# Result fetches from load 66 on, early writes on SyncE, and one chunk's sums on GpSimd in a fused attention and expert kernel

## The chip, the cores and the metric

The kernel runs on one core of a Trainium2 chip. The metric is the device time in microseconds of one execution, lower is better. Before the change the median of three runs is 244.75 us (243.41 to 244.93). A difference of about 1% is what a measurement of this kernel can tell from no change.

## What is computed

Two residual blocks on `x` of shape (4, 1024, 128), float32: causal attention, then a top-2 mixture of eight experts. Cut to what matters here:

```python
x = x + attention(layernorm(x))              # 16 heads folded into one 128x128 form, causal
h = layernorm(x)                             # 4096 tokens of 128 values
scores = softmax(h @ gate_w.T)               # 8 experts
top_scores, sel = top_k(scores, 2)
x_sorted = h[order]                          # the 8192 choices, grouped by expert
y = (silu(x_sorted @ w1[e]) * (x_sorted @ w3[e])) @ w2[e]
out = x + scatter_add(y * score)             # each token gets the sum of its two choices
```

## The kernel before

**Stages.** Up to about 120 us the kernel does the attention and sorts the tokens' rows by expert into a table in device memory (`expert_rows`, `xs` in the code). The rest, in which the change lies, is the expert stage. It works through NT = 71 tiles of 128 rows, tile 0 to tile 70, at one step for each tile.

**One step t.** SyncE (queue SP) loads the tile's rows into one of eight slots of `xt` (`load`, L358; the slot's turn comes when VectorE has copied the places out of it, `ycol_rdy`, L366). TensorE turns the tile four steps ahead (L732), multiplies by w1 and w3 (L714) and by w2 for the tile three steps back (L736). ScalarE copies weights (L851) and applies silu (L856). VectorE multiplies the halves (`gated`, L1192), copies the turned tile out (L1183) with its places (`keep_places`, L1175), and weights the result of the tile three steps back into `ysb` (L1187). GpSimd scatters `ysb` to the table of results in device memory (`choice_rows`, `yb` in the code) by an indirect DMA (`store`, L503 to L512). Only tiles 0 to 63 are stored. The last seven are added by matmuls with 0/1 matrices into two PSUM banks (`sow`, L652; `clear`, L645; the matrices are `picks`, L1204).

**Results.** The 4096 tokens are divided into eight chunks of four token tiles, chunk c = 0 to 7 (CHUNKS, L86). For a chunk, SP fetches the table rows of first and of second choices, two DMAs of 128 x 512 float32 into one of four slots of `yf`, which lies in XX (`fetch`, L394); a fetch waits until the slot's last chunk has been added (`sum1`). VectorE adds both to X (`add_choice`, L1336, k = 0 and 1), and then the chunk is written to `out` (`write`, L399), in one piece for chunk 0 and two for the others. A piece is half a chunk or a whole one (`pieces`, L92). A stored row is only safe to fetch once all the stores that may hold it have landed (`y_out`). Chunks 0 to 4 (N_EARLY = 5) need tiles 0 to 47, chunks 5 to 7 need tiles 0 to 63, and chunk 7 also gets the sown sums (L1371).

**Orders.** Each queue's order is written out by hand. On SP: loads; after load 62 the wait for 48 stores (L408) and fetch 0; fetches 1 to 4 after loads 64, 66, 68 and 70 (FETCH_AT, L88); the wait for 64 stores (L417); fetches 5 to 7; the writes of chunks 0 to 4; one last piece of chunk 7 once `sum2` says so (L423). On VectorE the adds of chunk 0 to 4 stand in the steps that ADD_AT (L89) names: k = 0 in the step itself, k = 1 in the next, so that each of the steps 56 to 59 and 61 to 66 has one add. The adds of chunks 5, 6 and 7 stand behind the three closing `out_pair`s, two behind each (L1364 to L1367). On ScalarE's queue stand the writes of chunks 5 and 6 and the other last piece of chunk 7 (L917 to L923). GpSimd has nothing behind its last store.

Of the kernel before, what the change touches and what calls it, by code (L numbers as in the profile page):

```python
# [23 lines left out]
B, S, D = 4, 1024, 128  # L24
E, H, K = 8, 256, 2
# [28 lines left out]
NT = MOST_TILES  # L54
# [24 lines left out]
LEAD, LAG = 4, 3  # L79
# [4 lines left out]
NF = N_TILES // FIN  # L84
ZF = 4
CHUNKS = [(0, 2), (4, 4), (6, 4), (12, 4), (14, 4), (20, 4), (22, 4), (28, 2)]  # L86
N_EARLY, N_LATER = 5, 7
FETCH_AT = [62, 64, 66, 68, 70]  # L88
ADD_AT = [56, 58, 61, 63, 65]  # L89


def pieces(c):  # L92

    a, apart = CHUNKS[c]
    return [(a, FIN)] if apart == 2 and c < NF - 1 else [(a, 2), (a + apart, 2)]
# [13 lines left out]
def build(nc, x, w_q, w_k, w_v, w_o, gate_w, w1, w2, w3, out):  # L109
    f32, bf16 = mybir.dt.float32, mybir.dt.bfloat16  # L110
    i32, u32 = mybir.dt.int32, mybir.dt.uint32
    ALU, ACT, AX = mybir.AluOpType, mybir.ActivationFunctionType, mybir.AxisListType
# [6 lines left out]
    with ctx:  # L119
        def sb(name, shape, dt=f32):  # L120
            return ctx.enter_context(nc.sbuf_tensor(name, shape, dt))
# [4 lines left out]
        def sem(name):  # L126
            return ctx.enter_context(nc.semaphore(name))


        X = sb("X", [P, N_TILES, VG])  # L130
# [67 lines left out]
        yf = XX[:, 0:ZF * K * FIN, :].rearrange("p (z k i) d -> p z k i d", z=ZF, k=K)  # L198
# [35 lines left out]
        Wt_rdy, y_rdy = sem("Wt_rdy"), sem("y_rdy")  # L234
        y_zero, low_rdy, lowf_rdy, pick_rdy, sown_mm = (
            sem("y_zero"), sem("low_rdy"), sem("lowf_rdy"), sem("pick_rdy"), sem("sown_mm"))
        sum2 = sem("sum2")
        assert NF - N_EARLY == LAG
        yf_in = [sem(f"yf_in{j}") for j in range(ZF)]
        sum0, sum1, out_done = sem("sum0"), sem("sum1"), sem("out_done")  # L240
# [9 lines left out]
        def blocks(u):  # L250

            return token_tile(u) % QT + 1
# [5 lines left out]
        def chunks(u):  # L258

            return sum(-(-blocks(v) // 4) for v in range(u))  # L260

        def token_tile(u):

            return ORDER[u]
# [36 lines left out]
        LAST = NF - 1  # L301
# [11 lines left out]
        def pair_bank(t):  # L313

            if t < LANES:
                return PAIR[t]
            return PAIR[LANES - RING + t % RING] if t < LAST_TURN else (t - LAST_TURN) % 2
# [12 lines left out]
        def _(sp):  # L330
# [27 lines left out]
            def load(m, pads=(), between=False):  # L358
                _, firsts = nc.values_load_multi_w_load_instructions(
                    row0[0:1, ds(m * LANES, LANES)], engines=[sp.engine], min_val=0, max_val=XS_ROWS - P,  # L360
                    skip_runtime_bounds_check_because=IN_RANGE)
                for j, r in enumerate(firsts):
                    if isinstance(m, int) and m * LANES + j >= NT:
                        break
                    if not isinstance(m, int) or m >= 1:
                        sp.wait_ge(ycol_rdy, m * LANES + j - LANES + 1)  # L366
                    sp.dma_start(xt[:, j, :], xs[ds(r, P), :]).then_inc(xt_in[j], 16)
                    for e in range(j, len(pads), LANES):
                        sp.dma_start(xs[ds(pads[e], P), :], padrows[:, e, :]).then_inc(padded, 16)
                    if between:  # L370
                        after_load(m * LANES + j)
# [22 lines left out]
            def fetch(c):  # L394
                wait(sp, sum1, c - ZF + 1)
                for k in range(K):
                    sp.dma_start(yf[:, c % ZF, k, :, :], yv[:, k, c, :, :]).then_inc(yf_in[c % ZF], 16)

            def write(c):  # L399
                sp.wait_ge(sum1, c + 1)  # L400
                for n, z in pieces(c):
                    sp.dma_start(ov[:, n:n + z, :], X[:, n:n + z, 0:D]).then_inc(out_done, 16)

            def after_load(t):

                if t == FETCH_AT[0]:
                    for q in range(OUT_LANES):
                        sp.wait_ge(y_out[q], 16 * len(range(q, NT0 + NEAR, OUT_LANES)))  # L408
                if t in FETCH_AT:
                    fetch(FETCH_AT.index(t))  # L410

            with sp.Fori(M0, FETCH_AT[0] // LANES) as m:
                load(m)
            for m in range(FETCH_AT[0] // LANES, M_TILES):
                load(m, between=True)
            for q in range(OUT_LANES):
                sp.wait_ge(y_out[q], 16 * len(range(q, LATER, OUT_LANES)))  # L417
            for c in range(N_EARLY, NF):
                fetch(c)
            for c in range(N_EARLY):  # L420
                write(c)

            sp.wait_ge(sum2, 1)  # L423
            n, z = pieces(LAST)[0]
# [5 lines left out]
        def _(pool):  # L430
# [72 lines left out]
            def store(r, q):  # L503

                pool.wait_ge(y_rdy, r * OUT_LANES + q + 1)
                if not isinstance(r, int):
                    pool.sem_inc(held, 1)
                    pool.wait_ge(pair_mm, r * OUT_LANES + q + 2 + LAG)
                    pool.sem_inc(held, 1)
                nc.gpsimd.indirect_dma_start(  # L510
                    yb, bass.IndirectOffsetOnAxis(ap=ycol[:, q, 0:1].bitcast(u32), axis=0),
                    ysb[:, q, :], None).then_inc(y_out[q], 16)  # L512
# [52 lines left out]
            with pool.Fori(NT0 // OUT_LANES, (NT - 1) // OUT_LANES) as r:  # L565
                for q in range(OUT_LANES):
                    store(r, q)


        @block.tensor  # L570
        def _(pe):
# [168 lines left out]
            def weights_of(m):  # L740

                _, w = nc.values_load_multi_w_load_instructions(
                    wcol[0:1, ds(m * LANES, LIST0 + LANES)], engines=[pe.engine], min_val=0,
                    max_val=(E - 1) * WIDE, skip_runtime_bounds_check_because=IN_RANGE)
                return w
# [62 lines left out]
        def _(act):  # L808
# [106 lines left out]
                silu(M_TILES - 1, j)  # L915

            for c in range(N_EARLY, N_LATER):  # L917
                act.wait_ge(sum1, c + 1)
                for n, z in pieces(c):
                    act.dma_start(ov[:, n:n + z, :], X[:, n:n + z, 0:D]).then_inc(out_done, 16)  # L920
            act.wait_ge(sum2, 2)
            n, z = pieces(LAST)[1]
# [4 lines left out]
        def _(dve):  # L927
            v = nc.vector
# [242 lines left out]
            def keep_places(r, q):  # L1171

                if not isinstance(r, int) or r >= 1:
                    dve.wait_ge(y_out[q], 16 * r)
                v.tensor_copy(ycol[:, q, :], xt[:, q % LANES, COL_DEST:COL_W + 1]).then_inc(ycol_rdy, 1)  # L1175

            def out_pair(r, q):

                t = r * OUT_LANES + q
                b = bank[pair_bank(t if isinstance(r, int) else OUT_LANES + q % RING)]  # L1180
                dve.wait_ge(pair_mm, t + 1)
                if not isinstance(r, int) or t < LAST_TURN:
                    v.tensor_copy(xT[:, (q + LEAD) % RING, :], b[:, 0:P]).then_inc(xT_rdy, 1)  # L1183
                    keep_places(r + (q + LEAD) // OUT_LANES, (q + LEAD) % OUT_LANES)
                if not isinstance(r, int) or t >= LAG:
                    n = (q - LAG) % OUT_LANES
                    v.tensor_scalar(ysb[:, n, :], b[:, P:P + D], ycol[:, n, 1:2], None, ALU.mult).then_inc(y_rdy, 1)  # L1187
# [143 lines left out]
            for j in range(4, LANES):  # L1331
                tile_step(0, j)

            pairs = X[:, :, 0:D].rearrange("p (n t) d -> p n t d", t=2)

            def add_choice(c, k):  # L1336

                a, apart = CHUNKS[c]
                Xc = pairs[:, a // 2:a // 2 + apart // 2 + 1:apart // 2, :, :]
                if k == 0:  # L1340
                    dve.wait_ge(yf_in[c % ZF], 16 * K * (c // ZF + 1))
                else:
                    dve.wait_ge(sum0, c + 1)
                v.tensor_tensor(Xc, Xc, yf[:, c % ZF, k, :, :].rearrange("p (n t) d -> p n t d", t=2),  # L1344
                                ALU.add).then_inc([sum0, sum1][k], 1)

            for t in range(LANES, OUT_LANES + LAG):
                tile_step(0, t)
# [5 lines left out]
            for t in range(NT0 + NEAR + LAG, NT):  # L1354
                tile_step(t // OUT_LANES, t % OUT_LANES)
                for k in range(K):
                    if t - k in ADD_AT:
                        add_choice(ADD_AT.index(t - k), k)
                if t == NT - LEAD - 1:
# [3 lines left out]
                        picks(STORED + 2 * (t - NT + LEAD) + n)  # L1363
            for t in range(NT - LAG, NT):  # L1364
                out_pair(*divmod(t + LAG, OUT_LANES))
                for k in range(K):
                    add_choice(N_EARLY + t - (NT - LAG), k)  # L1367
            for h, (n, z) in enumerate(pieces(LAST)):
                dve.wait_ge(sum1, NF)
                dve.wait_ge(sown_mm, h + 1)  # L1370
                v.tensor_tensor(X[:, n:n + z, 0:D], X[:, n:n + z, 0:D],  # L1371
                                ACC[h][:, 0:z * D].rearrange("p (n d) -> p n d", d=D),
                                ALU.add).then_inc(sum2, 1)
# [22 lines left out]
```

## Time and profile before

| what | value |
|---|---|
| median of three runs | 244.75 us |
| the profiled execution | 245.64 us |
| its span, first to last instruction | 243.9 us |
| TensorE matmul busy | 230.4 us, 94% |
| VectorE busy | 185.2 us, 76% |
| GpSimd busy | 162.5 us, 67% |
| ScalarE busy | 146.9 us, 60% |
| DMA over the span | 28.89 MB, mean 118 GB/s |

The profile is of one execution. The profiled execution took 1.74 us more than its span, and 0.89 us more than the median of the three runs. Engine names: PE is TensorE, DVE VectorE, ACT ScalarE, POOL GpSimd, SP SyncE; a name with q behind it is that engine's queue or sequencer. Matmuls are pipelined, so that a busy PE is not one at its peak; the spans on POOL are rough.

### The profile page before, as it was taken

How to read it: one execution, taken by the hardware profiler on the slowest of the kernel's cores; microseconds unless marked ns; L12 is line 12 of the kernel's file. 1: busy time of each engine (PE TensorE's matmuls, PEld its weight loads, DVE VectorE, ACT ScalarE, POOL GpSimd, SP SyncE). 2: the span in 40 equal slices, each digit the busy share in tenths (PEclk: the TensorE clock that was granted, in tenths of full speed). 3: DMA queues.
4: the chain of work that ended last, by engine and by line, in shares of the span. 5: the costliest groups of instructions: out<-in, count | busy, mean ns of one | idle time of the engine just before them, and what ended most of it. 6: DMA issues, size and time to landing. Idle time of an engine off the chain costs nothing.

```text
span 243.9 us, 6508 instructions
## 1 busy us (share of the span) xinstructions
PE 230.4 (94%) x1822; PEld 209.0 (86%) x1823; DVE 185.2 (76%) x845; ACT 146.9 (60%) x395; POOL 162.5 (67%) x204
## 2 busy tenths in 40 slices
PE   6989999999999999999999999999999999699971
PEld 6967887898888867776999999999999999699871
DVE  1467898888898789976897799667857475499962
ACT  2168877877767767755699656564747475456100
POOL 6530328878888888868587787777777777767300
PEclk9999999999999999999999999999999999999997
DMA  6999800101111111124133436443334331991298
GB/s 228 306 316 328 206 0 26 46 25 44 46 45 36 36 44 44 48 58 109 36 79 102 111 81 155 124 109 100 103 98 117 102 86 46 251 357 52 87 292 258
DMA packets 31946, 28.89 MB, mean 118 GB/s; under 512 B 4136, under 2 KB 26544, under 8 KB 31920
## 3 DMA queue, kind: packets, MB, share of 16 engines
q1 hardware_dynamic: 26448, 19.39, 29.1%
q0 software_dynamic: 4096, 8.53, 10.3%
q10 hardware_dynamic: 1376, 0.66, 0.9%
q8 instruction: 12, 0.20, 0.4%
q14 instruction: 14, 0.11, 0.1%
HBM read 16.34 MB, written 12.22 MB: 117 GB/s over the span
## 4 chain that ended last, share of the span: by engine, by line
PE 76%; DMA 7%; DVE 7%; POOL 2%; ACT 2%; SPq 2%; issue 2%; POOLq 0%; DVEq 0%
PE scores L590 12%; PE weighed L641 12%; PE scores L714 10%; PE turned L714 10%; PE turned L611 6%; PE scores L736 5%; DMA XX<-choice_rows 4%; PE mixed L601 3%; PE mixed L602 3%; DVE X L1344 3%; PE weighed L736 2%; PE mixed L736 2%; DMA choice_rows<-ysb,ycol 2%; POOL expert_rows L499 2%; DMA TL<-L_attn_w_o 2%
## 5 line engine op out<-in xcount | busy, mean ns | idle before, releaser
L510 POOL DMA_INDIRECT choice_rows<-ysb,ycol x64 | 64.0, 1000 | 20.7 <-issue 12.3
L499 POOL DMA_INDIRECT expert_rows<-rows,slots x64 | 64.5, 1007 | 18.2 <-issue 12.7
L851 ACT ACTIVATE Wt<-W 128x512 f32 x71 | 44.1, 625 | 15.6 <-issue 15.6
L714 PE MATMUL scores<-xT,Wt 128*128 128x128 f32 x288 | 38.1, 275 | 0.1
L590 PE MATMUL scores<-XX,TL 128*128 128x512 f32 (+3 forms) x96 | 36.8, 492 | 1.5 <-ACT TL L824 1.0
L641 PE MATMUL weighed<-TL,PT 128*128 128x136 f32 x272 | 37.0, 281 | 0.4 <-DVE X L973 0.3
L714 PE MATMUL turned<-xT,Wt 128*128 128x128 f32 x280 | 37.1, 275 | 0.0
L714 PEld LDWEIGHTS scores<-xT,Wt 128*128 128x128 f32 x288 | 35.0, 192 | 0.3 <-issue 0.3
L641 PEld LDWEIGHTS weighed<-TL,PT 128*128 128x128 f32 x272 | 33.7, 190 | 1.1 <-issue 0.8
L714 PEld LDWEIGHTS turned<-xT,Wt 128*128 128x128 f32 x280 | 34.1, 192 | 0.0
L961 DVE TENSOR_REDUCE negmax<-scores 128x1 f32<-128x128 f32 (+7 forms) x32 | 23.6, 737 | 6.6 <-PE scores L591 6.6
L445 POOL TENSOR_TENSOR rstd<-ve,halves 128x1 f32<-128x1 f32 x32 | 19.2, 601 | 12.9 <-DVE ve L986 12.4
L824 ACT ACTIVATE TL<-mixed 128x264 f32<-128x264 f32 x32 | 12.5, 391 | 22.5 <-PE mixed L602 21.6
L840 ACT ACTIVATE Pr<-scores,negmax 128x128 f32<-128x128 f32 (+7 forms) x32 | 23.9, 748 | 2.4 <-DVE negmax L961 2.4
L590 PEld LDWEIGHTS scores<-XX,TL 128*128 128x128 f32 x96 | 15.9, 192 | 10.2 <-issue 8.3
L736 PE MATMUL scores<-w_sb,g 128*128 x156 | 24.0, 276 | 0.6 <-DVE ysb L1187 0.6
L834 ACT ACTIVATE PT<-turned 128x512 f32<-128x512 f32 (+3 forms) x48 | 21.9, 492 | 2.4 <-PE turned L611 2.4
L856 ACT ACTIVATE sil<-turned 128x256 f32<-128x256 f32 x35 | 13.5, 384 | 15.7 <-PE turned L714 15.1
L611 PE MATMUL turned<-identf,Pr 128*128 128x128 f32 x144 | 21.1, 273 | 0.1
L736 PEld LDWEIGHTS scores<-w_sb,g 128*128 128x128 f32 x156 | 20.5, 191 | 0.8 <-issue 0.8
L856 ACT ACTIVATE sil<-scores 128x256 f32<-128x256 f32 x36 | 13.6, 378 | 12.0 <-PE scores L714 11.4
L1192 DVE TENSOR_TENSOR g<-sil,scores 128x256 f32<-128x256 f32 x36 | 14.9, 413 | 7.8 <-ACT sil L856 7.6
(178 smaller groups left out, 466.3 us busy)
## 6 DMA issues: line engine op xcount, KB each, us to landing
xt<-expert_rows SPq DMA_DIRECT2D x71, 66.0 KB
XX<-choice_rows SPq DMA_DIRECT2D x16, 256.0 KB, 3.9
W<-L_ffn_w SPq DMA_DIRECT2D x2, 1024.0 KB, 9.3
out<-X SPq DMA_DIRECT2D x9, 128.0 KB, 4.1
X<-L_attn_in_features SPq DMA_DIRECT2D x2, 512.0 KB, 7.5
expert_rows<-rows,slots POOLq DMA_INDIRECT x64, 2.5
choice_rows<-ysb,ycol POOLq DMA_INDIRECT x64, 2.3
out<-X ACTq DMA_DIRECT2D x5, 128.0 KB, 3.9
```

The source lines that it names most:

```text
L499: nc.gpsimd.indirect_dma_start(xs, bass.IndirectOffsetOnAxis(ap=slots[:, u, k:k + 1], axis=0), rows[:, u % ROWS_RING, k, :], None).then_in ...
L510: nc.gpsimd.indirect_dma_start(yb, bass.IndirectOffsetOnAxis(ap=ycol[:, q, 0:1].bitcast(u32), axis=0), ysb[:, q, :], None).then_inc(y_out[ ...
L590: mm(pS[u % 2][:, c:c + n * P], TL[:, token_tile(u), 0:P], keys, start=True, stop=c + 512 < w)
L611: i = nc.tensor.transpose(pT[n % 2][:, kt % 4 * P:(kt % 4 + 1) * P], Pr[:, u % 2, kt * P:(kt + 1) * P], identf[:, :])
L641: i = mm(weighed(u), PT[:, u % 2, kt * P:(kt + 1) * P], TL[:, first_key(u) + kt, P:], start=kt == 0, stop=kt == blocks(u) - 1)
L714: i = mm(bank[2 + j % RING][:, c * P:(c + 1) * P], Wt[:, j % RING, c * P:(c + 1) * P], xT[:, j % RING, :], start=True, stop=True)
L736: i = mm(b[:, P:P + D], g[:, (j - LAG) % RING, c * P:(c + 1) * P], w2_sb[:, ds(w + c * D, D)], start=c == 0, stop=c == H // P - 1)
L834: copy(PT[:, u % 2, 4 * c * P:4 * c * P + w], pT[n % 2][:, 0:w], ACT.Copy).then_inc(pt_ev, 1)
L840: copy(Pr[:, u % 2, 0:w], pS[u % 2][:, 0:w], ACT.Exp, bias=negmax[:, u:u + 1], scale=1.0, accum_out=rowsum[:, u:u + 1]).then_inc(p_rdy, 1)
L851: copy(Wt[:, j % RING, :], W[:, ds(w * (SET // WIDE), SET)], ACT.Copy).then_inc(Wt_rdy, 1)
L856: copy(sil[:, j % RING, :], bank[2 + j % RING][:, 0:H], ACT.Silu).then_inc(sil_rdy, 1)
L961: v.tensor_reduce(negmax[:, u:u + 1], pS[u % 2][:, 0:blocks(u) * P], AX.X, ALU.max, negate=True).then_inc(max_rdy, 1)
```

## The change

It does five things. SP fetches chunks 0 to 4 after loads 66 to 70 instead of 62 to 70 in steps of two, with the wait for 48 stores in front of the first; with that, loads 56 to 63 run in the loop that the loads before them run in. The adds of chunks 0 to 4 move to steps 59 to 66, with two adds in steps 62 and 65. SP writes chunks 0 to 4 in front of the wait for 64 stores, no longer behind fetches 5 to 7. Chunk 5's two adds go from VectorE to GpSimd, behind its last store, and ScalarE's write of chunk 5 waits for GpSimd. On VectorE the adds of chunks 6 and 7 now stand behind all three closing `out_pair`s. The counts that others wait for are adjusted by one (`summed`).

```diff
-FETCH_AT = [62, 64, 66, 68, 70]
-ADD_AT = [56, 58, 61, 63, 65]
+FETCH_AT = [66, 67, 68, 69, 70]
+ADD_AT = [59, 61, 62, 64, 65]
+BY_POOL = N_EARLY
...
+        def summed(c):
+
+            return c + 1 - (c > BY_POOL)
...
             def write(c):
-                sp.wait_ge(sum1, c + 1)
+                sp.wait_ge(sum1, summed(c))
...
             for m in range(FETCH_AT[0] // LANES, M_TILES):
                 load(m, between=True)
+            for c in range(N_EARLY):
+                write(c)
             for q in range(OUT_LANES):
                 sp.wait_ge(y_out[q], 16 * len(range(q, LATER, OUT_LANES)))
             for c in range(N_EARLY, NF):
                 fetch(c)
-            for c in range(N_EARLY):
-                write(c)
...
                 for q in range(OUT_LANES):
                     store(r, q)
+
+            pool.wait_ge(yf_in[BY_POOL % ZF], 16 * K * (BY_POOL // ZF + 1))
+            nc.gpsimd.tensor_tensor(chunk(BY_POOL), chunk(BY_POOL), fetched(BY_POOL, 0), ALU.add).then_inc(pool_sum0, 1)
+            pool.wait_ge(pool_sum0, 1)
+            nc.gpsimd.tensor_tensor(chunk(BY_POOL), chunk(BY_POOL), fetched(BY_POOL, 1), ALU.add).then_inc(pool_sum1, 1)
...
             for c in range(N_EARLY, N_LATER):
-                act.wait_ge(sum1, c + 1)
+                act.wait_ge(*((pool_sum1, 1) if c == BY_POOL else (sum1, summed(c))))
...
             for t in range(NT - LAG, NT):
                 out_pair(*divmod(t + LAG, OUT_LANES))
+            for c in range(BY_POOL + 1, NF):
                 for k in range(K):
-                    add_choice(N_EARLY + t - (NT - LAG), k)
+                    add_choice(c, k)
```

## Rows read from the trace of the kernel before

**Rows 1.** Spans and clocks: the core, its span, its mean granted TensorE clock.

```profile
core 0: 243.9 us, clock 0.993
```

**Rows 2.** Busy time by stretch: microseconds, each engine (instructions), TensorE clock, DMA share, GB/s.

```profile
219.00:229.40 10.40, 9.82 (x88) 9.61 (x88) 10.37 (x36) 4.38 (x10) 7.19 (x7) 1.00 0.20 67
...
231.00:236.00 5.00, 4.47 (x40) 4.29 (x40) 2.46 (x6) 0.00 (x0) 0.00 (x0) 1.00 0.92 279
236.00:242.00 6.00, 1.83 (x15) 1.45 (x13) 3.55 (x7) 0.00 (x0) 0.00 (x0) 0.88 1.14 344
```

**Rows 3.** The chain that ended last: start, microseconds, what it was.

```profile
204.57 2.23 DMA choice_rows<-ysb,ycol
...
206.88 0.33 SPq L397
...
227.06 2.24 DMA choice_rows<-ysb,ycol
...
229.45 0.32 SPq L397
```

**Rows 4.** Timeline of TensorE: start, microseconds, instruction, idle time before it and releaser.

```profile
206.33 0.27 PE L732 MATMUL weighed<-identf,xt 128*128 128x128 f32 x1
...
207.78 0.27 PE L732 MATMUL mixed<-identf,xt 128*128 128x128 f32 x1
...
211.51 0.30 PE L732 MATMUL scores<-identf,xt 128*128 128x128 f32 x1 [2.12 <-DMA xt<-expert_rows]
...
226.92 0.71 PE L736 MATMUL scores<-w_sb,g 128*128 x4 [0.58 <-DVE ysb L1187]
...
234.38 0.61 PE L736 MATMUL scores<-w_sb,g 128*128 x4
```

**Rows 5.** Timeline of VectorE, steps 56 to 62.

```profile
211.01 0.69 DVE L1344 TENSOR_TENSOR X<-X,XX 128x512 f32<-128x512 f32 x1 [3.29 <-DMA XX<-choice_rows]
...
217.09 0.41 DVE L1192 TENSOR_TENSOR g<-sil,scores 128x256 f32<-128x256 f32 x1
...
217.95 0.68 DVE L1344 TENSOR_TENSOR X<-X,XX 128x512 f32<-128x512 f32 x1
218.55 0.41 DVE L1192 TENSOR_TENSOR g<-sil,turned 128x256 f32<-128x256 f32 x1
```

**Rows 6.** GpSimd's stores: the 48th and the 64th, and landing times from 195 us on.

```profile
204.57 0.96 POOL L510 DMA_INDIRECT choice_rows<-ysb,ycol  x1 [0.30 <-issue]
...
227.06 0.96 POOL L510 DMA_INDIRECT choice_rows<-ysb,ycol  x1 [0.30 <-issue]
...
DMA to landing us min/median/max: 2.2/2.4/4.7
```

**Rows 7.** Timeline of the queues of SP and ACT: DMA issues.

```profile
207.91 1.61 SPq L367 DMA_DIRECT2D xt<-expert_rows  x2
...
232.49 6.50 SPq L402 DMA_DIRECT2D out<-X  x9
...
239.68 0.38 ACTq L923 DMA_DIRECT2D out<-X  x1
```

**Rows 8.** Timeline of VectorE at the end: adds of chunks 5 and 6, first sown sum.

```profile
233.78 1.42 DVE L1344 TENSOR_TENSOR X<-X,XX 128x512 f32<-128x512 f32 x2 [1.08 <-DMA XX<-choice_rows]
...
235.86 1.42 DVE L1344 TENSOR_TENSOR X<-X,XX 128x512 f32<-128x512 f32 x2 [0.40 <-DMA XX<-choice_rows]
...
238.90 0.42 DVE L1371 TENSOR_TENSOR X<-X,weighed 128x256 f32<-128x256 f32 x1
```

**Rows 9.** Groups on GpSimd by shape: count, busy us, mean ns, idle before.

```profile
L445 POOL TENSOR_TENSOR rstd<-ve,halves 128x1 f32<-128x1 f32 x32 | 19.2, 601 | 12.9 <-DVE ve L986 12.4
L441 POOL TENSOR_TENSOR rstd<-ve,halves 128x4 f32<-128x4 f32 x8 | 8.7, 1090 | 12.5 <-DVE ve L940 12.5
...
L462 POOL CAST identb<-identf 128x128 bf16<-128x128 f32 x1 | 0.3, 292 | 0.0
```

**Rows 10.** One line's instructions: ns min/median/max, first and last start.

```profile
L119 POOLq DRAIN  x1: 11068/11068/11068, 226.2 to 226.2; - x1
```

More of the change, by code:

```diff
@@ L236, in build @@
             sem("y_zero"), sem("low_rdy"), sem("lowf_rdy"), sem("pick_rdy"), sem("sown_mm"))
-        sum2 = sem("sum2")
+        sum2, pool_sum0, pool_sum1 = sem("sum2"), sem("pool_sum0"), sem("pool_sum1")
         assert NF - N_EARLY == LAG
@@ L260, in chunks, with chunk, fetched @@
             return sum(-(-blocks(v) // 4) for v in range(u))
+        def summed(c):
+            return c + 1 - (c > BY_POOL)
+        pairs = X[:, :, 0:D].rearrange("p (n t) d -> p n t d", t=2)
+        def chunk(c):
+            a, apart = CHUNKS[c]
+            return pairs[:, a // 2:a // 2 + apart // 2 + 1:apart // 2, :, :]
+        def fetched(c, k):
+            return yf[:, c % ZF, k, :, :].rearrange("p (n t) d -> p n t d", t=2)
         def token_tile(u):
@@ L1332, in _ @@
                 tile_step(0, j)
-            pairs = X[:, :, 0:D].rearrange("p (n t) d -> p n t d", t=2)
             def add_choice(c, k):
-                a, apart = CHUNKS[c]
-                Xc = pairs[:, a // 2:a // 2 + apart // 2 + 1:apart // 2, :, :]
                 if k == 0:
@@ L1342, in add_choice @@
                 else:
-                    dve.wait_ge(sum0, c + 1)
-                v.tensor_tensor(Xc, Xc, yf[:, c % ZF, k, :, :].rearrange("p (n t) d -> p n t d", t=2),
-                                ALU.add).then_inc([sum0, sum1][k], 1)
+                    dve.wait_ge(sum0, summed(c))
+                v.tensor_tensor(chunk(c), chunk(c), fetched(c, k), ALU.add).then_inc([sum0, sum1][k], 1)
             for t in range(LANES, OUT_LANES + LAG):
@@ L1365, in _ @@
                 out_pair(*divmod(t + LAG, OUT_LANES))
+            for c in range(BY_POOL + 1, NF):
                 for k in range(K):
-                    add_choice(N_EARLY + t - (NT - LAG), k)
+                    add_choice(c, k)
             for h, (n, z) in enumerate(pieces(LAST)):
-                dve.wait_ge(sum1, NF)
+                dve.wait_ge(sum1, summed(LAST))
                 dve.wait_ge(sown_mm, h + 1)
```

## The prediction

> **What bounds the kernel now.** I read the spans first [rows 1]: one core at nearly full clock, so nothing is lost to the clock. Then the chain that ended last. Up to 204 us it is TensorE, one step of 1.45 us after the other (206.33 to 207.78 [rows 4]), and the change touches nothing there. From 204.57 us it leaves TensorE, and everything that the change moves lies behind that point. Three limits follow each other in the last 39 us.
>
> First, a stall. SP stands between load 62 and load 63, waiting for the store of tile 47, which GpSimd began at 204.57 and which landed 2.23 us later [rows 3]. Only then do fetch 0 (206.88) and load 63 (207.91) go out [rows 3, 7]. TensorE, which turned tile 62 at 207.78, turns tile 63 at 211.51 instead of 1.45 us after it, so 2.28 us late; 2.12 of that is idle time put down to the load [rows 4]. VectorE at the same time waits 3.29 us for fetch 0, because its first add stands in step 56 [rows 5].
>
> Second, the last store. Tile 63 is stored from 227.06, and fetch 5 goes out at 229.45, 2.39 us later [rows 3, 6].
>
> Third, DMA bandwidth. Between 219 and 229.4 the queues move only 67 GB/s, and then 279 and 344 GB/s from 231 to 242 [rows 2]. That stretch holds six fetches (128 x 512 float32, 0.26 MB each, 1.57 MB) and all of the output, 2.10 MB, together 3.67 MB; 5 us at 279 and 6 us at 344 make 3.46 MB. The nine writes of chunks 0 to 4 begin only at 232.49 [rows 7], although the chunks were ready long before. The last piece is issued at 239.68 and the span ends at 243.9: 4.2 us, of which 2.3 us the engines still stream at the full rate [rows 2, 7].
>
> **The change part by part.** I go forward from 206.88 us, in the profiled execution's own time.
>
> *Fetches at 66 to 70.* The name suggests a later start, but the first fetch does not move: its wait for 48 stores ended at 206.8 and ends there still. What moves is loads 63 to 66, which now go out in front of that wait. Load 67 takes the place of load 63 in the queue, at about 207.9; load 63 needed 3.6 us (207.91 to the turn at 211.51) [rows 4, 7], and tile 67 is turned four steps later than tile 63, so it has some 3.5 us to spare. The others are queued one fetch each behind, about 1.5 us apart, as is their need. So the stall goes, and TensorE alone would be 2.3 to 2.7 us ahead. Price of the edit: nothing, and if the cover of 3.5 us were gone, the same stall would come back at tile 67.
>
> *Adds at 59 to 66.* In step 59 VectorE reaches the first add at about 210.7, and fetch 0 lands at 211.0 [rows 5], so 0.3 us of the 3.29 is left. Against that, ten adds now stand in eight steps. A step with one add takes 1.46 us (217.09 to 218.55), the add 0.60 of it (217.95 to 218.55), so a step without is 0.86 [rows 5]. From the end of the first add at 211.6 there are seven steps and nine adds: 7 x 0.86 + 9 x 0.60 = 11.4, to 223.0. TensorE's steps would be done by then, so VectorE is late by at most 2 us, which the lead of three to four steps takes up until step 69. That step was at 226.92, behind a VectorE result [rows 4]. The new value is 223.0 plus 0.3 for the places, 0.3 for the product and 0.4 for the result and its passing: 224.1. TensorE is 2.8 us ahead there.
>
> *The last store.* Here the gain is smaller. GpSimd has a backlog at tile 47: 0.96 us for a store and 0.30 between two, with nothing waited for [rows 6]. Without the stall it runs on at 1.26 us: 204.57 + 16 x 1.26 = 224.8 for tile 63 instead of 227.06. VectorE has that tile ready by 222.4, so GpSimd sets it. Fetch 5 goes out 2.39 us later, at 227.2: 2.25 us earlier than before.
>
> *Writes in front of the wait.* Nine pieces took 6.50 us of issue on SP [rows 7]. Write 4 waits for the add that ends at 223.0, and its two pieces are out by 224.5; the wait behind it lasts to 227.2. So 2.7 us hide it, and without that cover it would delay fetches 5 to 7 one for one. The 1.31 MB run where 67 GB/s were moved [rows 2] and leave 2.36 MB for the end. At 279 to 344 GB/s these take 6.9 to 8.5 us from 228.8 on, to at most 237.3. DMA bandwidth stops being the limit.
>
> *The end.* VectorE's three closing results no longer stand behind adds that wait for DMA. TensorE's last pair was at 234.38, 7.46 us after step 69 [rows 4]: now 231.6, and its result is written by 232.6. Fetch 6 landed by 235.86, 6.4 us after fetch 5 went out [rows 3, 8]; the upper bound is thus 233.6. The lower one, with 1.05 MB at 344 GB/s after 1.6 us without data, is 231.8. I take 232.9, nearer the upper one, since it is measured with hardly fewer bytes ahead. Four adds at 0.71 [rows 8] give 235.7, against 238.90. The two sown sums take 0.7, so the last piece is issued at 236.5, 3.2 us earlier. From there to the end it was 4.2 us under full load. The lowest bound is the landing of a half as large store, 2.2 [rows 6], with 0.4 of issue and 0.3 of closing: 2.9. With the queue nearly empty I take 3.4. Span end: 239.9.
>
> *GpSimd's sums.* No two-input add of this width is in the trace. The cast of 128 columns took 292 ns, some 2 ns a column with all its start; 512 columns with one input are 0.9 us, with two at most twice that, 1.7 [rows 9]. The other side is the power, at 0.60 us for one column and 163 ns for each further one [rows 9], which is another kind of arithmetic; the value is nearer the cast. I take 1.3. Fetch 5 lands at 231.5 (4.3 us after its issue, as before [rows 3, 8]), so both are done at 234.1 and chunk 5's write is out a microsecond later, in front of chunk 6's. Not on the path.
>
> The Trainium skill, GPSIMD Engine Reference, section "Elementwise — side-by-side cycle accounting", gives 2.6 cycles an element for this add, 4497 ns for 2048 columns; an estimate from it is 1.1 to 1.3 us. With it the sum would be the same.
>
> *Sum.* 239.9 is 4.0 us under the span of 243.9. The profiled execution was 1.74 us over its span and 0.89 over the median, so the median to expect is 239.9 + 0.85, about 240.8. With both bounds it is 239.9 to 242.3.
>
> **The rivals.**
>
> *A, the sum as above:* 240.8.
>
> *B, the last store lands no earlier.* Either the early writes share the DMA engines with the last stores (landing went up to 4.7 us while fetches were running [rows 6], 2.3 more than taken), or VectorE's pile of ten adds makes GpSimd wait for tile 63. Then fetch 5 goes out at 229.4 again and only the emptier queue is gained: 240.8 + 2.25 = 243.0. For it: 0.5 MB of writes 3 and 4 go out between 221.5 and 224.5. Against it: they have mostly landed when store 63 begins to move.
>
> *C, GpSimd and VectorE hold each other up.* GpSimd's two adds run from 231.5 to 234.1 and VectorE's first at 232.9. If the later one stands still until the other ends, VectorE loses 1.2 us: 242.0. The Trainium skill, SBUF — State Buffer, section "SBUF: two separate sides", has such a rule: GpSimd and a VectorE instruction with two SBUF inputs take turns at a shared port, each for a whole instruction. No row here shows two such adds at once.
>
> *D, slower: chunk 5 holds ScalarE's queue.* The write of chunk 5 stands in front of chunk 6's and of the last piece. It is late if GpSimd's adds are slow or can't begin. One row makes me wary: GpSimd's closing drain lasted 11.07 us from 226.2 on, though its last store ran only to 228.0 [rows 6, 10]. Held likewise, to some 235, with the adds at 1.3, the sums are done at 237.6, the four pieces in front take 2 us and the last 3.4: 243.0 in the span, still no loss. It becomes one of over 1% when the adds take 4.9 us each from 231.5. At 10 ns a column, between the cast's 2 and the power's 163 [rows 9], with its start of 0.5 they take 5.6 each: 242.7 + 2 + 3.4 = 248.1, so 248.9. Against it: the powers, of the same instruction, run between scatters without any such hold.
>
> **How the numbers follow.** A has 0.60, B 0.20, C 0.13, D 0.07. The likeliest is 240.8. The range runs from 239.4, just under A's lower bound, to 244.0, which takes in C and most of B with a microsecond of scatter, and leaves D out. Faster by over 1% means under 242.3: nearly all of A, two thirds of C and a little of B, 0.70. Slower by over 1% is D, 0.07. The rest, 0.23, is the same.
>
> **What would show it.** In the profile after: the turns of tiles 62 to 66 1.45 us apart with no wait for a load; VectorE's first add of a chunk in step 59 with under 0.5 us of wait; store 63 begun at 224.8 and fetch 5 at 227.2; nine writes issued between 214 and 224.5 and DMA far over 67 GB/s in that stretch; step 69 at 224.1; GpSimd's two adds at about 1.3 us from 231.5; the last piece issued at 236.5 and about 3.4 us from there to the end. A fetch 5 at 229 means B; VectorE's adds of chunk 6 stretched over 1 us mean C; ScalarE's write of chunk 5 behind 238 means D. What would make all of it wrong is a load that is late again at tile 67 or a fetch 0 that lands later because fetch 1 now follows it at once.

## The result and the profile after

The changed kernel is slower by a little: 246.03 us median (244.56 to 248.59, 19 runs) against 244.19 us (242.61 to 245.22, 19 runs) for the kernel before. The ratio is 1.007, with a 95% interval of 1.0053 to 1.0086. 240.8 was forecast, with a range up to 244.0. By the bound of 1% this is the same; by its interval it is a loss of 0.5 to 0.9%.

The profiled span is 245.0 us. A line of the kernel before stands 14 to 19 lines further down in the changed one, those at the top and the last ones aside. First the stall, in TensorE's timeline (start, us, instruction):

```profile
208.17 0.27 PE L751 MATMUL mixed<-identf,xt 128*128 128x128 f32 x1
...
209.62 0.27 PE L751 MATMUL scores<-identf,xt 128*128 128x128 f32 x1
...
211.07 0.27 PE L751 MATMUL scores<-identf,xt 128*128 128x128 f32 x1
...
224.95 0.71 PE L755 MATMUL scores<-w_sb,g 128*128 x4 [0.90 <-DVE ysb L1206]
```

It is gone: tiles 62, 63 and 64 are turned 1.45 us apart, where before 3.73 us lay between the first two [rows 4]. Step 69 is at 224.95 instead of 226.92. VectorE's first add stands in step 59 and waits for nothing, against 3.29 us [rows 5]:

```profile
210.84 0.34 DVE L1206 TENSOR_SCALAR ysb<-scores,ycol 128x128 f32<-128x128 f32 x1
211.10 0.71 DVE L1359 TENSOR_TENSOR X<-X,XX 128x512 f32<-128x512 f32 x1
```

Next, GpSimd's timeline: six of its last stores, then chunk 5's two adds.

```profile
216.14 1.48 POOL L524 DMA_INDIRECT choice_rows<-ysb,ycol  x1 [0.30 <-issue]
217.92 1.15 POOL L524 DMA_INDIRECT choice_rows<-ysb,ycol  x1 [0.30 <-DVE ysb L1206]
...
221.91 1.42 POOL L524 DMA_INDIRECT choice_rows<-ysb,ycol  x1 [0.30 <-PE scores L755]
223.63 1.16 POOL L524 DMA_INDIRECT choice_rows<-ysb,ycol  x1 [0.30 <-DVE ysb L1206]
225.09 0.95 POOL L524 DMA_INDIRECT choice_rows<-ysb,ycol  x1 [0.30 <-issue]
226.35 1.07 POOL L524 DMA_INDIRECT choice_rows<-ysb,ycol  x1 [0.30 <-issue]
232.88 1.27 POOL L584 TENSOR_TENSOR X<-X,XX 128x512 f32<-128x512 f32 x1 [5.45 <-DMA XX<-choice_rows]
234.22 1.26 POOL L586 TENSOR_TENSOR X<-X,XX 128x512 f32<-128x512 f32 x1
```

The store of tile 63 begins at 226.35, only 0.7 us earlier than before [rows 6]. Its landing took 2.91 us, against 2.24 [rows 3], and fetch 5 goes out at the same time as before, as the chain shows:

```profile
226.35 2.91 DMA choice_rows<-ysb,ycol
...
229.40 0.34 SPq L411
```

From there the end is shorter. VectorE waits for fetch 6 and then has its four adds:

```profile
235.41 2.75 DVE L1359 TENSOR_TENSOR X<-X,XX 128x512 f32<-128x512 f32 x4 [1.99 <-DMA XX<-choice_rows]
238.19 0.42 DVE L1386 TENSOR_TENSOR X<-X,weighed 128x256 f32<-128x256 f32 x1
```

The first sown sum is at 238.19 (238.90 before [rows 8]), and the last piece is issued at 238.98 (239.68 [rows 7]). The results are in memory by 241. The span ends at 245.0. What lies between is in the waits of SP from 235 us on (line, releaser, us, times, longest) and in the drains with which each queue closes (ns; start):

```profile
SPq L120 <- PEq L120: 3.8, 1, 3.8
SPq L120 <- DMA out<-X: 1.9, 1, 1.9
```

```profile
L120 PEldq DRAIN  x1: 1372/1372/1372, 233.5 to 233.5; - x1
L120 POOLq DRAIN  x1: 10537/10537/10537, 234.2 to 234.2; - x1
L120 DVEq DRAIN  x1: 686/686/686, 238.3 to 238.3; - x1
L120 ACTq DRAIN  x1: 152/152/152, 239.4 to 239.4; - x1
...
L120 SPq DRAIN  x1: 12/12/12, 241.1 to 241.1; - x1
...
L120 SPq EVENT_SEMAPHORE  x1: 17/17/17, 244.9 to 244.9; - x1
```

SP is done at 241.1 and then stands 3.8 us in the closing barrier, where the queues wait for each other. The wait is put down to PE, but PE's drain was over at 234.9. The one that was still running is GpSimd's: 234.2 + 10.54 = 244.74. Its last add ended at 235.48, so 9.26 us of that drain lie behind all of GpSimd's work. Before, the same drain began at 226.2 and was over at 237.3 [rows 10], 9.25 us behind the last store and 6.6 us ahead of the end of the span, so it cost nothing there.

### The profile page after: what moved, and what is told of

Same layout as the page of the kernel before. It is cut to its first block, busy times and chain, and to the rows that moved or that the text cites. A ratio compares the mean times of both kernels' runs of the same rounds, so it can differ in the third digit from the quotient of the medians.

```text
span 245.0 us, 6518 instructions
## 1 busy us (share of the span) xinstructions
PE 229.8 (94%) x1822; PEld 208.9 (85%) x1823; DVE 184.6 (75%) x843; ACT 146.4 (60%) x395; POOL 165.3 (67%) x206
## 4 chain that ended last, share of the span: by engine, by line
PE 80%; DMA 5%; DVE 4%; POOL 3%; ACT 2%; issue 2%; ACTq 1%; SPq 1%; DVEq 0%; POOLq 0%
PE scores L609 12%; PE weighed L660 12%; PE scores L733 12%; PE turned L733 12%; PE turned L630 6%; PE scores L755 6%; PE mixed L620 3%; PE mixed L621 3%; PE weighed L755 3%; PE mixed L755 3%; DMA XX<-choice_rows 2%; DVE X L1359 2%; POOL expert_rows L513 2%; DMA TL<-L_attn_w_o 2%; PE scores L751 1%
## 5 line engine op out<-in xcount | busy, mean ns | idle before, releaser
L853 ACT ACTIVATE PT<-turned 128x512 f32<-128x512 f32 (+3 forms) x48 | 21.8, 490 | 2.4 <-PE turned L630 2.4
L1194 DVE COPY ycol<-xt 128x2 f32<-128x2 f32 x71 | 13.4, 192 | 8.3 <-DMA choice_rows<-ysb,ycol 8.1
```

The lines of the kernel that those rows point to most:

```text
L853: copy(PT[:, u % 2, 4 * c * P:4 * c * P + w], pT[n % 2][:, 0:w], ACT.Copy).then_inc(pt_ev, 1)
```

## The experiments

Two theories. **Theory 1**: GpSimd's closing drain takes over 9 us, and the two sums push it past the landing of the results. **Theory 2**: the gain went into the last store, so that fetch 5 goes out no earlier.

**Chunk 5 back to VectorE.**

```diff
-            pool.wait_ge(yf_in[BY_POOL % ZF], 16 * K * (BY_POOL // ZF + 1))
-            nc.gpsimd.tensor_tensor(chunk(BY_POOL), chunk(BY_POOL), fetched(BY_POOL, 0), ALU.add).then_inc(pool_sum0, 1)
...
-            for c in range(BY_POOL + 1, NF):
                 for k in range(K):
-                    add_choice(c, k)
+                    add_choice(N_EARLY + t - (NT - LAG), k)
```

> The changed kernel with chunk 5's two adds back on VectorE, in the closing order of before. Theory 1, GpSimd's closing drain: it ends some 9.3 us after GpSimd's last instruction, wherever that is, and the kernel can't end before it. With the last store as the last instruction (about 227.4) it ends near 236.7 and is hidden, so the results' landing sets the end, at about 241 in the profile: span 241.3, some 2.6 us or 1% under before. Theory 2, the late fetch: fetch 5 goes out no earlier than before and that alone ate the gain: then the kernel is no faster than the changed one, about 245, and the drain is of no matter.

Measured: ratio 0.9919 (0.9887 to 0.9951), span 240.6. Its closing drain:

```profile
L120 POOLq DRAIN  x1: 12435/12435/12435, 223.8 to 223.8; - x1
```

It ended at 236.2, ahead of the results again, so it is hidden. By the ratios the changed kernel lies 1.5% above this one, as theory 1 says. The closing order went back too, but with the changed kernel's order kept (sums_last, below) it is 1.7%, so it is the place of the two adds that counts. That the late fetch alone ate the gain (theory 2) is refuted, since this version would then be no faster than the changed one. A share it may have: fetch 5 goes out at 228.41, only 1.0 us earlier than before, where 2.25 had been forecast.

**A late memset, and a late wait.** Behind GpSimd's last store of the kernel before; late_wait has the first line alone:

```diff
+            pool.wait_ge(sum2, 1)
+            nc.gpsimd.memset(late[:, :], 0.0)
```

> The kernel before with one memset of 128 x 1 on GpSimd, behind its last store, which waits for the first sown sum (239.3 in the profile of before) and which nobody reads. Theory 1: its end at 239.5 plus 9.3 for the drain plus 0.2: span 249.0, 5 us over before. Theory 2: 243.9 as before.

> The same without the memset: GpSimd's queue only waits for the first sown sum, then the kernel ends. It tells two forms of theory 1 apart. 1a: the 9.3 us run from the last instruction that GpSimd executed; they are over at 237.3 and the wait costs nothing: span 243.9. 1b: the drain is 9.3 us of work that begins when the queue reaches it: 239.4 + 9.3 + 0.2, span 248.9. Theory 2: 243.9.

Measured: spans 247.2 and 248.0, one time of each, 248.94 and 249.81 us, against a median of 244.39 for the kernel before on the same chip. The first sown sum came at 237.14 and 237.99 here, earlier than the expectations assumed, so the spans are shorter than expected by as much. First the drain of the one with the memset, then the other's:

```profile
L119 POOLq DRAIN  x1: 9337/9337/9337, 237.6 to 237.6; - x1
```

```profile
L119 POOLq DRAIN  x1: 9214/9214/9214, 238.6 to 238.6; - x1
```

An instruction of 0.1 us, and even a wait alone, cost the kernel over 4 us. In late_wait the last store was over 11.3 us ahead of the drain, but that does not count: form 1b holds, the drain is 9.2 us of work that begins when the queue comes to it.

**GpSimd's sums alone,** with the new closing order: fetches and writes as in the kernel before.

> The kernel before with only chunk 5's sums on GpSimd and the new closing order; fetches and writes stand where they stood. Theory 1: fetch 5 lands at about 233.8, the adds take 2 x 1.27, to 236.4, the drain ends at 245.7: span 245.9, 2 us over before. Theory 2: VectorE has two adds less and loses nothing: 243.2 to 243.9.

Measured: span 245.3, one time of 247.04 us. GpSimd's adds, its closing drain, and VectorE's four adds (ns min/median/max):

```profile
232.76 1.26 POOL L584 TENSOR_TENSOR X<-X,XX 128x512 f32<-128x512 f32 x1 [6.21 <-DMA XX<-choice_rows]
234.10 1.70 POOL L586 TENSOR_TENSOR X<-X,XX 128x512 f32<-128x512 f32 x1
```

```profile
L120 POOLq DRAIN  x1: 10970/10970/10970, 234.1 to 234.1; - x1
```

```profile
L1359 DVE TENSOR_TENSOR X<-X,XX x4: 678/692/1640, 234.0 to 237.0; 128x512 f32<-128x512 f32 x4
```

The drain ended at 245.1, 9.27 us behind the last add, as theory 1 says. And here is rival C, which the changed kernel itself doesn't show: where the two engines' adds meet, one of VectorE's takes 1.64 us instead of 0.69 and GpSimd's second 1.70 instead of 1.26.

**What the drain works off.** No part of the computation: x is copied to out, and GpSimd issues n indirect DMAs, waits for each, and ends with a memset.

> Not the computation: x is copied to out by two DMAs of SP, and GpSimd does one memset after the first of them and ends. It measures the closing drain of GpSimd where GpSimd has issued no DMA. Theory a, the drain's 9.2 us belong to DMAs that GpSimd has issued: under 0.5 us here. Theory b, every end of GpSimd's queue costs it: 9.2 us.

> The same with one indirect DMA of 128 x 128 float32 on GpSimd, which has landed before the memset. Theory a: 9.2 us if the price is fixed once there is any such DMA, far less (under 2 us) if it grows with their number, which is 128 in the kernel. Theory b: 9.2 us, as without.

> Not the computation: the copy of x with 16 indirect DMAs of 128 x 128 on GpSimd, each waited for, and then the memset. Theory a2, the closing drain takes a fixed price for each indirect DMA that GpSimd issued, landed or not: from 0.16 us with none, 0.26 with one and 9.25 with the kernel's 128, some 0.07 us each: 1.3 us with 16. Theory a3, the kernel's 9.2 us come from something else in it (its size, its loop, the last DMA's landing): under 0.5 us here.

> The same with 64 indirect DMAs. Theory a2: 0.16 + 64 x 0.071 = 4.7 us. Theory a3: under 0.5 us.

Measured, the drains with none, 1, 16 and 64:

```profile
L113 POOLq DRAIN  x1: 159/159/159, 10.5 to 10.5; - x1
```

```profile
L113 POOLq DRAIN  x1: 258/258/258, 17.8 to 17.8; - x1
```

```profile
L113 POOLq DRAIN  x1: 1492/1492/1492, 55.1 to 55.1; - x1
```

```profile
L113 POOLq DRAIN  x1: 5418/5418/5418, 174.8 to 174.8; - x1
```

Each contains the memset's 0.1 us. (1.49 - 0.16)/16 and (5.42 - 0.16)/64 are both 0.08 us for a DMA; the kernel's 9.2 us for 64 scatters and 64 stores are 0.07. Theory a2 holds: the price grows with the indirect DMAs that GpSimd has issued, though every one has landed. In the four small kernels the time that passes grows with their number too, but time alone is not it: after 11 us more, late_wait's drain was no longer. Every one of these DMAs moves 128 rows, so whether the price goes by DMAs or by their rows was not tested, nor why it is a little lower in the kernel.

**Paid once or each time?** The changed kernel with a drain ahead of the sums.

```diff
+            nc.gpsimd.drain()
             pool.wait_ge(yf_in[BY_POOL % ZF], 16 * K * (BY_POOL // ZF + 1))
```

> The changed kernel with an explicit drain on GpSimd between its last store and chunk 5's sums. Theory a2 with payment once: this drain takes the 9.2 us, from about 227.4 to 236.6, the sums run to 239.2, and the closing drain finds nothing new and takes under 0.5 us; chunk 5's and 6's writes and the last piece follow on ScalarE's queue until 241.3, span about 243.3, under the changed kernel's 245.0. If every drain goes over all of the kernel's DMAs again, the closing one takes 9.2 us too and the span is 248.6.

Measured: span 243.8, one time of 245.53 us. The new drain and the closing one:

```profile
L583 POOLq DRAIN  x1: 11723/11723/11723, 224.1 to 224.1; - x1
```

```profile
L120 POOLq DRAIN  x1: 1691/1691/1691, 237.5 to 237.5; - x1
```

The first ended at 235.8; the closing one was over at 239.2, 0.06 us behind the last add (237.54 + 1.59). It is paid once. Two waits and two adds stand behind the first drain, so it is not such instructions that cost it. The span is 1.2 us under the changed kernel's, although the sums come over 3 us later, but one time, 245.53, lies within the changed kernel's range and shows no gain. The adds meet here too: one of VectorE's takes 1.63 us, GpSimd's 1.50 and 1.59.

**The other parts of the change.** Chunk 5 is VectorE's in all of these; one part alone each, then all six closing adds behind the three closing results, then two placements that should help the last store.

```diff
 fetch_move_alone:    writes behind fetches 5 to 7 again
 early_writes_alone:  FETCH_AT = [62, 64, 66, 68, 70], ADD_AT = [56, 58, 61, 63, 65]
 sums_last:           for c in range(N_EARLY, NF): ... behind the loop of out_pairs
 single_adds:         sums_last, ADD_AT = [59, 61, 63, 65, 67], write(4) behind fetch 7
 three_early:         sums_last, write(3) and write(4) behind fetch 7
```

> Of the change only the moved fetches and adds; the writes of chunks 0 to 4 stand behind fetches 5 to 7 again, chunk 5 is VectorE's. If DMA bandwidth is what the end is made of, 3.67 MB follow fetch 5 (at about 228.3, its store now lands without writes beside it): with 1.6 us of start and 0.31 MB a us until 241.7, span about 243, hardly better than before. If bandwidth is not the limit, it is as fast as the version with early writes, 240.6 to 241.

> Of the change only the early writes. The stall of 2.3 us at tile 63 stays, fetch 5 goes out at about 229.4 as before, and from there it is as long as in the version without GpSimd's sums (228.41 to 240.6, 12.2 us): span 241.6, 1% under before. If the gain came from the moved fetches, it stays at 243.9.

> The version without GpSimd's sums, with all six adds of chunks 5 to 7 on VectorE behind the three closing results. If VectorE's queue sets the first sown sum, two results of 0.26 us are out of the way, and the span is 0.5 us shorter: 240.1. If the landing of fetches 6 and 7 sets it, 240.6 as without.

> As sums_last, but no step has two adds: the adds of chunks 0 to 4 stand in steps 59 to 68, one in each, and chunk 4 is written behind fetch 7. Theory S, GpSimd's stores are stretched (1.42 to 1.76 us for 0.96) where two adds follow each other on VectorE: the stretches go, store 63 begins some 1.3 us earlier, fetch 5 at about 227, span about 239. Rival: the stretches come with the phase that the two engines fall into or with the full DMA queues; then fetch 5 stays at 228 or later and the span at 240 to 240.6.

> As sums_last, but only chunks 0 to 2 are written in front of the wait; chunks 3 and 4 go behind fetch 7. If the writes of chunks 3 and 4 are what slows the last store's landing (3.30 us in sums_last, 2.23 in the versions with nothing beside it), it lands in 2.2 to 2.4 us and fetch 5 goes out 1 us earlier against fetch 0; the end carries 0.52 MB more, some 1.6 us of DMA time beside VectorE's adds, so the span is 0 to 1 us shorter than sums_last's. If the slow landing comes from the fetches before, it stays at 3 us or more and the span gets longer by up to a microsecond.

Measured, in us; the columns between ratio and span are differences between rows of one profile each, whose run need not be a typical one (the profiled run of before took 1.5 us more than its median, that of fetch_move_alone 1.9 less). Fetch 0 is the common start, since up to there the profiles differ by up to 1.8 us.

| kernel | ratio to before (95%) | fetch 0 to store 63 | its landing | fetch 0 to fetch 5 | fetch 5 to first sown sum | sown sum to end | span |
|---|---|---|---|---|---|---|---|
| before | 1 | 20.2 | 2.2 | 22.6 | 9.5 | 5.0 | 243.9 |
| changed | 1.007 (1.005 to 1.009) | 19.3 | 2.9 | 22.3 | 8.8 | 6.8 | 245.0 |
| no_pool_sums | 0.992 (0.989 to 0.995) | 19.4 | 2.3 | 21.8 | 9.1 | 3.1 | 240.6 |
| fetch_move_alone | 1.000 (0.997 to 1.004) | 18.6 | 2.2 | 21.0 | 9.2 | 5.1 | 240.7 |
| early_writes_alone | 0.994 (0.991 to 0.997) | 20.3 | 2.2 | 22.7 | 10.0 | 3.1 | 241.2 |
| sums_last | 0.990 (0.987 to 0.994) | 19.3 | 3.3 | 22.8 | 8.5 | 3.1 | 239.9 |
| single_adds | 0.995 (0.992 to 0.997) | 19.1 | 3.8 | 23.0 | 8.5 | 3.1 | 240.1 |
| three_early | 0.994 (0.991 to 0.997) | 19.9 | 2.7 | 22.7 | 8.9 | 3.1 | 240.0 |

The column in front of the span is where the early writes pay: with them 3.1 us lie between the sown sum and the end, without them 5.0 to 5.1 (the changed kernel's 6.8 hold the drain). This fits the forecast of bandwidth: the changed kernel's DMA moved 157 GB/s at the end (last number), where that of before moved 344 [rows 2].

```profile
235.00:240.90 5.90, 0.00 (x0) 0.00 (x0) 3.43 (x6) 0.00 (x0) 0.49 (x1) 0.72 0.52 157
```

The early writes alone give 0.6%. The moved fetches alone give nothing that can be measured; the times on which that ratio rests run from 242.44 to 245.99, those of early_writes_alone from 242.47 to 243.62. Only the fastest was profiled, so its short span doesn't speak against the ratio, and what makes the others longer was not seen. With all three closing results ahead of the adds, the way from fetch 5 to the sown sum was 8.5 us instead of 9.1 in no_pool_sums. sums_last has the lowest median, 242.07 us, 1% under before and 1.7% under the changed kernel by their ratios, though its interval overlaps that of no_pool_sums.

For the last store theory S is not borne out. Without double adds GpSimd's stores are still stretched:

```profile
218.52 1.31 POOL L525 DMA_INDIRECT choice_rows<-ysb,ycol  x1 [0.30 <-DVE ysb L1202]
220.13 1.16 POOL L525 DMA_INDIRECT choice_rows<-ysb,ycol  x1 [0.30 <-DVE ysb L1202]
221.60 1.17 POOL L525 DMA_INDIRECT choice_rows<-ysb,ycol  x1 [0.30 <-DVE ysb L1202]
223.07 1.23 POOL L525 DMA_INDIRECT choice_rows<-ysb,ycol  x1 [0.30 <-issue]
```

They no longer reach 1.4 us or more, but there are four of them, and store 63 begins only 0.3 us earlier than in sums_last. In the changed kernel the two longest stores end, at 217.62 and 223.33, within 0.03 us of a copy of places on VectorE that itself took 0.35 us, where others of its kind took 0.15:

```profile
217.24 0.35 DVE L1194 COPY ycol<-xt 128x2 f32<-128x2 f32 x1
...
222.95 0.35 DVE L1194 COPY ycol<-xt 128x2 f32<-128x2 f32 x1
```

So both are late together there. What stretches the stores was not settled.

The landing took 2.3 to 3.8 us in the versions that have both the moved fetches and the early writes, and 2.2 where one of them is missing. Writes that share the DMA engines with the store don't explain it alone: in early_writes_alone the last of them goes out only 0.3 us ahead of store 63 (by 225.46, and 225.77), and it lands in 2.23. In single_adds, where the store began at 224.60 and landed at 228.4, the DMA rows (us, engines, TensorE clock, DMA share, GB/s) are:

```profile
225.00:226.00 1.00, 1.00 (x11) 1.00 (x10) 1.00 (x3) 0.01 (x1) 0.56 (x1) 1.00 0.13 25
226.00:227.00 1.00, 1.00 (x11) 1.00 (x10) 1.00 (x4) 0.37 (x1) 0.00 (x0) 1.00 0.19 62
227.00:228.00 1.00, 1.00 (x11) 1.00 (x10) 1.00 (x4) 0.00 (x0) 0.00 (x0) 1.00 0.03 4
```

Its 64 KB moved between 226 and 227, and then hardly anything did for the last 1.4 us. With two of the early writes taken away (three_early) the landing is 2.66, between the two values expected, and a row of stretched stores from 209 us on took that gain back. What makes the landing late stays open.

## Why the prediction was wrong, point by point

**GpSimd's sums: "Not on the path". This is the step that failed.** The adds were costed well: 1.3 us taken, 1.27 and 1.26 measured. The Trainium skill, GPSIMD Engine Reference, section "Elementwise — side-by-side cycle accounting", gave an estimate of 1.1 to 1.3, and this trace agrees. (Of the bounds from rows, 0.9 us for one input doesn't follow: four times the cast's 292 ns are 1.17. The 1.3 doesn't hang on it.) What was missed is what comes behind them. The row was on the table [rows 10], and rival D even quoted it, but read it as a hold that might delay the adds. A drain of 11 us at the end of the queue is work of that queue: whoever puts an instruction in front of it moves it. Moved from 228.0 to 235.5, it ended at 244.7. With the results in at 241.1 the kernel ended 3.9 us later, where 0.3 had been forecast. Of the 5.1 us that the span lies over the forecast of 239.9, 3.6 are the drain, and the other 1.5 lie ahead of it. The drain alone turns the gain into a loss: with the adds on VectorE the ratio is 0.99.

**And the sums bought nothing.** The two adds take 1.4 us on VectorE [rows 8]. In the changed kernel VectorE stood 1.99 us waiting for fetch 6 at that point, time in which it could have made them. sums_last, where it does, needs 8.5 us from fetch 5 to the sown sum, the changed kernel 8.8.

**The last store: 2.25 us forecast, 0.05 measured (229.45 to 229.40).** Rival B was right in the fact; its causes are not borne out. Two terms were mis-sized. The 16 steps from the 48th store to the 64th were taken at 1.26 us each, 20.2 in all; they took 21.6 (204.76 to 226.35), since four of the stores between ran 1.15 to 1.48 us instead of 0.96. The landing was taken as before and took 0.7 us longer. The crowding that B supposed was tested and doesn't explain this alone, and GpSimd never waited for tile 63, B's other reason; the cause stays open. The profile of before had stretched stores too, six of 1.05 to 1.16 us from 218 on, of which this is one:

```profile
222.68 1.15 POOL L510 DMA_INDIRECT choice_rows<-ysb,ycol  x1 [0.30 <-DVE ysb L1187]
```

The forecast took its 0.96 from the stretch from 204 to 213 us, where GpSimd waits for nothing and no store was stretched.

**The stall: right.** No load was late, TensorE ran at 1.45 us a step, and VectorE's pile of adds put step 69 at 224.95, against 224.1 forecast. The 0.85 more is mostly one wait of VectorE for ScalarE in front of step 64's product:

```profile
218.83 0.42 DVE L1211 TENSOR_TENSOR g<-sil,scores 128x256 f32<-128x256 f32 x1 [0.59 <-ACT sil L875]
```

**The early writes: right in place, and worth more than forecast.** Nine pieces went out from 214.37 to 224.85, and DMA moved then what the end no longer had to. From the issue of the last piece to SP's end there were 2.1 us, less than the 3.1 that the forecast of 3.4 to the span's end allowed. Of the loss of 2.5 us at the last piece this gave 1.0 back, so the results were in at 241.1 where 239.6 had been worked out.

**Rival C** did not take place in the changed kernel, because the late fetch 6 kept the two engines' adds all but apart: VectorE's begin at 235.41, GpSimd's end at 235.48. In pool_sums_alone it did, with 1.64 us for 0.69. The Trainium skill, SBUF — State Buffer, section "SBUF: two separate sides", has GpSimd and such VectorE instructions exclude each other at a shared port; those rows agree.

**The chances** gave 0.07 to a loss of over 1%, all of it on rival D's slow adds. With the drain seen as work behind the last instruction, the sum from the same rows would have been 231.5 + 2.6 + 9.2 + 0.2 = 243.5 for the span, about 244.4 as a median: no gain, and with the late fetch a loss.

## What to carry to other kernels

Look at how each queue closes: a drain can be hidden only because its engine is done early, as GpSimd's was here, and in these kernels GpSimd with 128 indirect DMAs behind it had to be done over 9 us ahead of the end. Before work is given to an idle engine, check that the busy one is not waiting at that very point, since then nothing is bought. Where the end streams at the full DMA rate, look for what can be written earlier: all five versions here that did so and let GpSimd end early were faster than before, by 0.5 to 1%.

## What the runs showed of the hardware

GpSimd's closing drain took 0.16 us with no indirect DMA, 0.26 with one, 1.49 with 16, 5.42 with 64, and 9.2 to 9.3 behind the last instruction with the kernel's 128, in all eleven versions of it without another drain. It does not run down while GpSimd idles: after 11 us in which the queue only waited it still took 9.21. It is paid once: behind an explicit drain the closing one ended 0.06 us behind the last add.

Where adds of 128x512 with two inputs ran on GpSimd and VectorE at once, GpSimd's took 1.50 to 1.70 us instead of 1.26 and one of VectorE's 1.63 to 1.64 instead of 0.69 (pool_sums_alone, drain_first).
